# Edge embeddings laid into the gather buffers, gathers that add on landing

### What does this kernel compute?

```python
def _genconv(h, edge_attr, src, dst, w1, b1, g1, bb1, w2, b2, t):
    msg = jax.nn.relu(h[src] + edge_attr) + EPS_MSG
    m = msg * t
    seg_max = jax.lax.stop_gradient(jax.ops.segment_max(m, dst, num_segments=N))
    ex = jnp.exp(m - seg_max[dst])
    denom = jax.ops.segment_sum(ex, dst, num_segments=N)
    alpha = ex / (denom[dst] + 1e-16)
    agg = jax.ops.segment_sum(msg * alpha, dst, num_segments=N)
    out = h + agg
    z = jax.nn.relu(_layernorm(out @ w1 + b1, g1, bb1))
    return z @ w2 + b2
...
h = x @ enc_node_w + enc_node_b
e = edge_attr @ enc_edge_w + enc_edge_b
h = _genconv(h, e, src, dst, ...)
for i in range(1, L):
    z = jax.nn.relu(_layernorm(h, ln_g[i], ln_b[i]))
    h = h + _genconv(z, e, src, dst, ...)
return jax.nn.relu(_layernorm(h, ln_g[0], ln_b[0]))
```

### Which lines change?

The embedding is kept edge by edge, in the layout of the gathered rows. It is put into the gather buffer first (by ScalarE in the first layer, by a load in the later ones), and the gathers add to it as they land. TensorE transposes the sums into PSUM. The edge bias moves from the embedding to the bias of the relu. The buffers `e_in` and `zsrc` become one ring of 14 buffers `msg`. In the first layer embeddings run six chunks ahead (`LEAD`), and a gather waits until the embedding of its buffer has been stored to memory; in later layers it waits for the load.

```diff
-RING = 7
+RING = 14
...
-AHEAD = RING - 1
+AHEAD = RING - 2
+LEAD = 6
...
-        e_in = [sb(f"e_in{b}", [P, CH]) for b in range(RING)]
-        zsrc = [sb(f"zsrc{b}", [P, SUB, 2, H]) for b in range(RING)]
+        msg = [sb(f"msg{b}", [P, SUB, 2, H]) for b in range(RING)]
+        msg_flat = [m[:, :, :, :].rearrange("p t h c -> p (t h c)") for m in msg]
...
             def load_e(c):
-                sp.dma_start(e_in[c % RING][:, :], e_cols[c, :, :]).then_inc(e_loaded[c % RING], 16)
+                sp.dma_start(msg_flat[c % RING], e_rows[c, :, :]).then_inc(e_loaded[c % RING], 16)
...
-                for c in range(NCH):
+                def load_and_store(c):
                     if c + 2 < NCH:
                         sp.wait_ge(attr_tp, done(c))
                         load_attr(table, c + 2)
                     sp.wait_ge(e_ready, c + 1)
-                    sp.dma_start(e_cols[c, :, :], e_in[c % RING][:, :]).then_inc(e_stored[c % RING], 16)
+                    sp.dma_start(e_rows[c, :, :], msg_flat[c % RING]).then_inc(e_stored[c % RING], 16)
+                for c in range(LEAD):
+                    load_and_store(c)
+                for c in range(NCH):
+                    if c + LEAD < NCH:
+                        load_and_store(c + LEAD)
...
             def next_layer(g0):
                 for c in range(NCH):
-                    sp.wait_ge(x_mm, done(g0 + (c - 1)))
+                    sp.wait_ge(x_mm, done(g0 + (c + AHEAD - RING)))
                     load_e((c + AHEAD) % NCH)
...
-                    if c >= RING or not first_layer:
-                        pool.wait_ge(x_mm, done(g0 + (c - RING)))
-                        pool.sem_inc(pool_passed, 1)
+                    if first_layer:
+                        pool.wait_ge(e_stored[c % RING], 16 * (c // RING + 1))
+                    else:
+                        pool.wait_ge(e_loaded[c % RING], (l - 1) * (16 * USES) + 16 * (c // RING + 1))
+                    pool.sem_inc(pool_passed, 1)
                     for h in range(2):
                         for t4 in range(SUB):
                             pool.indirect_dma_start(
-                                zsrc[c % RING][:, t4, h, :], None, z_rows,
-                                bass.IndirectOffsetOnAxis(idx_all[:, h, t4, c:c + 1].bitcast(U32), 0)).then_inc(gathered[c % RING], 16)
+                                msg[c % RING][:, t4, h, :], None, z_rows,
+                                bass.IndirectOffsetOnAxis(idx_all[:, h, t4, c:c + 1].bitcast(U32), 0),
+                                compute_op=ALU.add).then_inc(gathered[c % RING], 16)
...
                 def edge_embedding(c):
                     act.wait_ge(e_mm, c + 1)
                     if c >= RING:
-                        act.wait_ge(e_stored[c % RING], 16 * (c // RING))
-                    act.activation(e_in[c % RING][:, :], pA[:, :], ACT.Identity, bias=edge_b2[:, :]).then_inc(e_ready, 1)
+                        act.wait_ge(x_mm, done(c - RING))
+                    act.activation(msg_flat[c % RING], pA[:, :], ACT.Copy).then_inc(e_ready, 1)
...
-                    act.activation(r[s][:, :], pX[s][:, :], ACT.Relu).then_inc(r_done, 1)
+                    act.activation(r[s][:, :], pX[s][:, :], ACT.Relu, bias=edge_b2[:, :]).then_inc(r_done, 1)
...
                 def edge_linear(c):
                     pe.wait_ge(attr_sb, done(c))
-                    pe.matmul(pA[:, :], edge_w2[:, :], attr_t[:, :], start=True, stop=True).then_inc(e_mm, 1)
+                    for t4 in range(SUB):
+                        last = pe.matmul(pA[:, t4 * P:(t4 + 1) * P], attr_t[:, t4:CH:SUB], edge_w2[:, :], start=True, stop=True)
+                    last.then_inc(e_mm, 1)
...
-                def add_edges(c):
-                    if first_layer:
-                        pe.wait_ge(e_ready, c + 1)
-                    else:
-                        pe.wait_ge(e_loaded[c % RING], value(pe, (l - 1) * (16 * USES)) + 16 * (c // RING + 1))
+                def messages_to_channels(c):
+                    pe.wait_ge(gathered[c % RING], value(pe, l * (128 * USES)) + 128 * (c // RING + 1))
                     pe.wait_ge(sw_done, done(g0 + (c - 2)))
-                    pe.matmul(pX[c % 2][:, :], ident[:, :], e_in[c % RING][:, :], start=True, stop=False, skip_group_check=True)
-
-                def add_nodes(c):
-                    pe.wait_ge(gathered[c % RING], value(pe, l * (128 * USES)) + 128 * (c // RING + 1))
                     for t4 in range(SUB):
-                        last = pe.matmul(pX[c % 2][:, t4:CH:SUB], zsrc[c % RING][:, t4, :, :].rearrange("p h c -> p (h c)"), ident[:, :],
-                                         start=False, stop=(t4 == SUB - 1), skip_group_check=True)
+                        last = pe.transpose(pX[c % 2][:, t4:CH:SUB], msg[c % RING][:, t4, :, :].rearrange("p h c -> p (h c)"), ident[:, :])
                     last.then_inc(x_mm, 1)
```

More of the change, by code:

```diff
@@ L80, in program @@
         max_cols = nc.dram_tensor("max_cols", (H, HALF), F32, kind="Internal").ap()
-        e_cols = nc.dram_tensor("e_cols", (NCH, P, CH), F32, kind="Internal").ap()
+        e_rows = nc.dram_tensor("e_rows", (NCH, P, CH), F32, kind="Internal").ap()
         rank_of = nc.dram_tensor("rank_of", (E,), I32, kind="Internal").ap()
@@ L191, in program @@
         dst_all = sb("dst_all", [NP, SB], I32)
[L192 to L196, removed]
+        dst_all_f = msg_flat[0][0:NP, 0:SB]
+        is_node = msg_flat[1][0:NP, 0:SB]
+        nth = msg_flat[2][0:NP, 0:SB]
+        rank_part = msg_flat[3][0:NP, 0:SB]
+        no_add = msg_flat[4][0:NP, 0:SB]
         ones_col = sb("ones_col", [NP, 1])
@@ L368, in first_layer @@
             def first_layer(table):
-                for c in range(2):
-                    load_attr(table, c)
-                for c in range(NCH):
+                def load_and_store(c):
                     if c + 2 < NCH:
@@ L375, in first_layer @@
                     sp.wait_ge(e_ready, c + 1)
-                    sp.dma_start(e_cols[c, :, :], e_in[c % RING][:, :]).then_inc(e_stored[c % RING], 16)
+                    sp.dma_start(e_rows[c, :, :], msg_flat[c % RING]).then_inc(e_stored[c % RING], 16)
+                for c in range(2):
+                    load_attr(table, c)
+                for c in range(LEAD):
[3 more added lines that the diff above has]
+                        load_and_store(c + LEAD)
                     if c >= 1:
@@ L382, in first_layer @@
                 for c in range(AHEAD):
-                    sp.wait_ge(e_stored[c], 16 * USES)
                     sp.wait_ge(x_mm, done(NCH - RING + c))
@@ L579, in layer @@
                 if first_layer:
-                    attr_to_sb(0)
-                    edge_embedding(0)
+                    for c in range(LEAD):
+                        attr_to_sb(c)
+                        edge_embedding(c)
                 for c in range(NCH):
                     messages(c)
-                    if first_layer and c + 1 < NCH:
-                        attr_to_sb(c + 1)
+                    if first_layer and c + LEAD < NCH:
+                        attr_to_sb(c + LEAD)
                     if c >= 1:
                         copy_out(c - 1)
-                    if first_layer and c + 1 < NCH:
-                        edge_embedding(c + 1)
+                    if first_layer and c + LEAD < NCH:
+                        edge_embedding(c + LEAD)
                     exps(c)
@@ L758, in layer @@
                 if first_layer:
-                    attr_to_channels(0)
-                    edge_linear(0)
+                    for c in range(LEAD):
+                        attr_to_channels(c)
+                        edge_linear(c)
                     pe.matmul(pH[0:NP, 0:NK], zeros_b[:, :], zeros_b[:, 0:NK], start=True, stop=False, **hist_mm)
                 falls(0)
-                add_edges(0)
                 for c in range(NCH):
-                    add_nodes(c)
-                    if first_layer and c + 1 < NCH:
-                        attr_to_channels(c + 1)
+                    messages_to_channels(c)
+                    if first_layer and c + LEAD < NCH:
+                        attr_to_channels(c + LEAD)
                     if c >= 1:
                         back(c - 1)
-                    if first_layer and c + 1 < NCH:
-                        edge_linear(c + 1)
+                    if first_layer and c + LEAD < NCH:
+                        edge_linear(c + LEAD)
                     if first_layer and 0 <= c - 1 - HOT_AT < NHB:
@@ L784, in layer @@
                         falls(c + 1)
-                        add_edges(c + 1)
                 back(NCH - 1)
```

### What did one profiled run look like?

How to read it: one execution, slowest core, us unless ns; L and a number is a source line. 1 busy time by engine, 2 the same in 40 slices (tenths; PEclk the granted TensorE clock), 3 DMA queues, 4 the chain that set the end, 5 groups by cost and what they waited for, 6 DMA issues and landing times.

```text
span 4436.7 us, 38976 instructions
## 1 busy us (share of the span) xinstructions
PE 2477.5 (56%) x9917; PEld 1760.0 (40%) x9917; DVE 2917.8 (66%) x3908; ACT 1818.0 (41%) x3473; POOL 3134.4 (71%) x3248
## 2 busy tenths in 40 slices
PE   4666666665455555555455555555544555555553
PEld 2444444443333333333243333333333333333333
DVE  5777777776466666666556666666655666666664
ACT  2444444454344444444334444444433444444443
POOL 3777777776477777777557777777755777777773
PEclk9888878888567676667656666676756676666665
DMA  3444444444144444444324444444423444444441
GB/s 88 136 136 138 135 139 133 140 137 144 41 120 118 118 118 118 120 118 119 87 65 122 119 118 118 118 118 120 118 65 87 120 121 118 118 118 118 119 119 47
DMA packets 419942, 506.73 MB, mean 114 GB/s; under 512 B 189115, under 2 KB 190247, under 8 KB 419700
## 3 DMA queue, kind: packets, MB, share of 16 engines
q1 hardware_dynamic: 308294, 393.85, 27.6%
q0 software_dynamic: 108352, 109.48, 11.8%
q10 hardware_dynamic: 3054, 0.71, 0.1%
HBM read 216.21 MB, written 287.39 MB: 114 GB/s over the span
## 4 chain that ended last, share of the span: by engine, by line
POOL 52%; issue 18%; DMA 2%; DVE 2%; PE 1%; ACT 0%; POOLq 0%; DVEq 0%; SPq 0%
POOL zsrc L482 50%; POOL node_sw L491 2%; DMA z_rows<-z 1%; DMA sw_rows<-seam_sw 0%; DMA node_sw<-sw_rows,row_idx 0%; PE pX L804 0%; DVE z L1161 0%; PE pR L825 0%; DVE rden L1132 0%; POOLq L478 0%; PE pT L816 0%; ACT sq L609 0%; DVE z L1164 0%; DMA seam_sw<-sw_rows 0%; DMA zsrc<-z_rows,idx_all 0%
## 5 line engine op out<-in xcount | busy, mean ns | idle before, releaser
L482 POOL DMA_INDIRECT zsrc<-z_rows,idx_all x3136 | 3010.5, 960 | 1108.4 <-issue 1019.8
L735 PE MATMUL pX<-ident,zsrc 128*128 128x128 f32 x3136 | 771.6, 423 | 1643.0 <-DMA zsrc<-z_rows,idx_all 1643.0
L735 PEld LDWEIGHTS pX<-ident,zsrc 128*128 128x128 f32 x3136 | 660.6, 311 | 2021.3 <-DMA zsrc<-z_rows,idx_all 2019.7
L1020 DVE TENSOR_TENSOR_SCAN M<-pR,M,u 128x512 f32<-128x512 f32 x392 | 503.2, 1284 | 998.9 <-ACT u L563 998.7
L561 ACT ACTIVATE r<-pX 128x512 f32<-128x512 f32 x392 | 234.0, 597 | 1894.5 <-PE pX L735 1894.5
L1034 DVE TENSOR_TENSOR_SCAN S<-decay,S,pX 128x512 f32<-128x512 f32 x392 | 500.9, 1278 | 253.4 <-ACT decay L568 240.4
L746 PE MATMUL pT<-ident,S 128*128 128x128 f32 x1568 | 628.9, 405 | 51.3 <-DVE W L1038 51.1
L746 PE MATMUL pT<-ident,W 128*128 128x128 f32 x1568 | 618.3, 399 | 0.0
L730 PE MATMUL pX<-e_in,ident 128*128 128x512 f32 x784 | 527.9, 760 | 7.2 <-ACT e_in L555 7.2
L1038 DVE TENSOR_TENSOR_SCAN W<-decay,W,pX 128x512 f32<-128x512 f32 x392 | 501.8, 1280 | 13.8
L576 ACT ACTIVATE sw_out<-pT 128x512 f32<-128x512 f32 x784 | 417.1, 582 | 22.4 <-PE pT L746 22.2
(11 more groups left out here) (158 smaller groups left out, 1861.7 us busy)
## 6 DMA issues: line engine op xcount, KB each, us to landing
sw_rows<-sw_out SPq DMA_DIRECT2D x784, 256.0 KB, 2.7
e_in<-e_cols SPq DMA_DIRECT2D x300, 256.0 KB, 2.8
zsrc<-z_rows,idx_all POOLq DMA_INDIRECT x3136
max_cols<-M SPq DMA_DIRECT2D x392, 128.0 KB, 2.3
attr_in<-in_edge_attr_dram SPq DMA_DIRECT2D x196, 128.0 KB
e_cols<-e_in SPq DMA_DIRECT2D x98, 256.0 KB, 2.1
z_rows<-z SPq DMA_DIRECT2D x5, 781.2 KB
node_sw<-sw_rows,row_idx POOLq DMA_INDIRECT x100, 3.3
```

The lines of the kernel that those rows point to most:

```text
L482: pool.indirect_dma_start(zsrc[c % RING][:, t4, h, :], None, z_rows, bass.IndirectOffsetOnAxis(idx_all[:, h, t4, c:c + 1].bitcast(U32), 0) ...
L735: last = pe.matmul(pX[c % 2][:, t4:CH:SUB], zsrc[c % RING][:, t4, :, :].rearrange("p h c -> p (h c)"), ident[:, :], start=False, stop=(t4 ...
L1020: v.tensor_tensor_scan(M[s][:, 1:CH + 1], pR[s][:, :], u[s][:, :], M[s1][:, CH:CH + 1], ALU.add, ALU.max).then_inc(m_done, 1)
```

### What were the times without the change?

| | us |
|---|---|
| median of 3 runs (lowest, highest) | 4438.01 (4434.17, 4439.56) |
| the profiled execution, its own time | 4438.76 |
| its span in the profile | 4436.7 |
| GpSimd busy | 3134.4 (71%) |
| VectorE busy | 2917.8 (66%) |
| TensorE matmuls busy | 2477.5 (56%) |
| ScalarE busy | 1818.0 (41%) |
| chain that ended last: GpSimd, issue | 52%, 18% |

### Faster or slower?

Run time went up by 43.9%.

The changed kernel takes 6387.5 us (6385.22 to 6388.85, 8 runs) against 4438.41 us before: a ratio of 1.4391, 95% interval 1.4376 to 1.4407, so 44% slower. The forecast was 4475 us, at most 5100.

The account below looks back on a forecast made before the run. The prediction took GpSimd's gathers to bound the edge phase: 4438 us plus 15 us of late start is 4453, and some 22 us for the adds gave 4475 us, range 4445 to 5100.

Parts of the forecast that it names:

- Bound by GpSimd, with nothing to gain: Edge phase: GpSimd's 3,136 gathers, busy 3010.5 us of a 4436.7 us span, set the end; nothing in the sum gains.
- TensorE's 527.9 us of embedding adds: TensorE, edge phase: removing the embedding add saves 527.9 us off the path, as TensorE waits for gathers; worth about zero.
- a ring of 14 buffers frees nothing: Gather buffers: gathers waited only 0.6 us in all for a free one, so 14 instead of 7 gives nothing back.
- The late start: Start of the gathers: the first waits for embedding 0 in memory, starting near 74 instead of 58.67, 15 us later.
- The price of an add: Each of GpSimd's 3,136 gathers: adding costs perhaps 0.007 us more, some 22 us in all, with little behind it.
- The only stand-in that it had: Gather of wider rows: 1.222 us busy, 0.262 us above; at that price gathers add 820 us, about 5275 us.
- The other way that it weighed: First layer's gathers: deeper run-ahead absorbs the late start, time stays about 4436 us; chance of within 0.2%: 0.10.

### Why was the prediction wrong?

**The main cause.** An adding gather costs GpSimd 1.550 us where a plain one costs 0.944 (medians), and GpSimd's chain of 3,136 gathers sets the end. The gathers' busy time grew from 3010.5 to 4943.5 us, by 1933.0 us of the 1949.1 us that the kernel lost. It is shown from both sides: with the add taken out of the changed kernel and nothing else, 4451.97 us and 0.958 us mean for a gather; with the add alone put into the kernel before, 6299.48 us and 1.553 us. It is no transfer time: with a quarter of the bytes an adding gather took 1.550 us all the same, at 6374.35 us.

**What the 0.606 us consists of.** Adding gathers of 128, 64 and 16 rows took 1.550, 1.421 and 1.309 us; plain ones of 128 and 64 rows 0.944 and 0.908. A line through the adding ones of 128 and 16 rows gives 2.15 ns per row on 1.275 us, one through the plain ones 0.56 ns per row on 0.872 us. So about 0.40 us of the extra is fixed for each adding instruction, and 128 x (2.15 - 0.56) = 0.20 us goes with the rows. The intercepts are extrapolated, and the plain line rests on two sizes only. What GpSimd does in the fixed part, no run shows.

The Trainium skill, GPSIMD Engine Reference, section 4 "When to use GPSIMD", says that a pair of the engine's cores builds such a transfer, one core writing the read descriptors and the other the write descriptors (a descriptor is the record that tells a DMA engine what to move). The price by the row, and the indifference to bytes, agree with an engine that prepares descriptors.

The Trainium skill, Collectives: The Full Stack, section "The bandwidth ceiling: the fold count and why AG ≠ RS ≠ AR", says of the adding transfer of a reduce-scatter that it reads two sources and takes two read descriptors for each chunk. No run here shows whether an adding gather is built so. What the traces show is more packets: with 128, 64 and 16 rows an adding gather made 144, 80 and 32, that is 16 and one for each row, while a plain one made 32 with 128 rows and with 64. The price for each row rose from 0.56 to 2.15 ns, more than a doubling. And the 0.40 us that is fixed doesn't come with packets: an adding gather of 16 rows makes no more of them than a plain one of 128, and took 1.309 us against 0.944.

**Bound by GpSimd, with nothing to gain: right.** The prediction held that GpSimd's gathers set the end, that TensorE's 527.9 us of embedding adds lay beside the path, and that a ring of 14 buffers frees nothing. The changed kernel with plain gathers has the larger ring and no embedding adds, and it took not less time but 1.0020 times that of before (1.0010 to 1.0029).

**The late start: right, with a price somewhat too large.** The prediction put the first gather near 74 us and the loss at 15 us. The gather started at 74.99 instead of 58.67, 16.3 us later; the changed kernel with plain gathers lost about 9 us by its ratio (4 to 13 by the interval). Part of the late start was won back: the gathers of that kernel were 4.8 us less busy in sum (3005.7 against 3010.5).

**The price of an add: this step failed, and it is the whole miss.** The prediction named the possibility, found no row for it, and then put 0.007 us on each gather, 22 us in all. The extra measured 0.606 us by the medians, 0.616 by the means. The only stand-in that it had, the wider gather of node rows at 0.262 us more, was itself under half of the truth; and even the 5275 us that it gave was left outside the range, which ended at 5100. The direction, slower, was right; the size was off by a factor of more than fifty (1949.1 us against 37).

**The other way that it weighed didn't come about.** That was that the first layer's gathers lose time to disturbances, and that a deeper run-ahead absorbs the late start. There was such time: the first layer's 784 gathers took 49.4 us more than 0.944 us each before. Nearly all of it fell on gathers that began while VectorE built a one-hot table, and in the changed kernel with plain gathers it was still 44.8 us. A loss clear of zero stayed.

### What carries over to other kernels?

Before a step is moved into an instruction of the engine that sets the end, price that instruction in its new form, and multiply: at 3,136 instructions on the path each 0.1 us is 314 us, and an unpriced term of that kind calls for a wide range, not for a small guess. Work taken off an engine that waits returned nothing here: in the changed kernel with plain gathers TensorE was busy 1787.3 us instead of 2477.5, its transposes waited 2353.9 us for gathers instead of 1643.0, and the time was no shorter. Where GpSimd's gathers bound a kernel, adding on landing is dear, 0.606 us more for a gather of 128 rows here, and since about 0.40 us of it is fixed, small adding gathers cost the most for each row; it can pay only where it takes at least that much other work off GpSimd.

### What did the runs show of the hardware?

- An adding gather's time on GpSimd didn't depend on the bytes: 1.550 us for rows of 256 and of 64 bytes. It depended little on the rows: an eighth of them took 1.309 us.
- A gather of 128 rows made 32 packets plain ((108,352 - 8,000 of the node gathers) / 3,136) and 144 adding; the bytes were the same, 109.48 MB. The 8,000 are 80 for each of 100 node gathers: while 25 of them ran alone on that queue, at the end of the first layer, it moved 2,000 packets.
- An adding gather that began while VectorE's one-hot instruction ran, whose two operands lie in SBUF, took up to 1.02 us longer in the lines shown (2.57 us instead of 1.55): the rest of that instruction less some 0.13 us, 160 times in two kernels. A gather already under way when the instruction began took its 1.55 us. The Trainium skill, SBUF — State Buffer, section "Who interferes with whom", says that a VectorE instruction with two SBUF inputs contends with a GpSimd instruction that reads SBUF; the trace agrees, as a gather has its indices in SBUF, and shows that the loss depends on when the two meet (1.75 us where the gather began 1.12 us into the instruction).
